# A vision tower of two layers: sort batches of 160 keys, earlier weight loads and another order of VectorE's and ScalarE's work

**Profile.** One profiled execution on the slowest core, in us unless ns is written; L12 is line 12 of the kernel. 1 busy time (PEld: TensorE's weight loads), 2 busy tenths in 40 slices (PEclk: granted clock), 3 DMA queues, 4 the chain that ended last, 5 costly groups with the idle time before them and its releaser, 6 DMA issues. The chain is left out here.

```text
span 934.4 us, 10924 instructions
## 1 busy us (share of the span) xinstructions
PE 467.4 (50%) x3581; PEld 363.8 (39%) x3581; DVE 606.8 (65%) x2312; ACT 214.8 (23%) x450; POOL 212.3 (23%) x214
## 2 busy tenths in 40 slices
PE   5955675756048775577589987414003990000000
PEld 5744675635037111346368867403002680000000
DVE  4999699847684997439468775537975123240687
ACT  2346957036120232001200010103000420000121
POOL 0000000000000000000100000047777777735704
PEclk9997787877557898779786775557555875555555
DMA  8000000011000000000100000020111111411102
GB/s 175 1 1 2 1 2 2 1 26 22 3 1 3 1 0 1 2 1 1 23 0 1 1 1 1 5 42 10 10 10 42 11 10 10 42 5 41 10 1 45
DMA packets 30786, 13.26 MB, mean 14 GB/s; under 512 B 25321, under 2 KB 30057, under 8 KB 30449
## 3 DMA queue, kind: packets, MB, share of 16 engines
q1 hardware_dynamic: 21664, 9.04, 3.9%
q0 software_dynamic: 6144, 2.37, 3.6%
q10 hardware_dynamic: 2904, 0.98, 0.7%
HBM read 8.48 MB, written 3.90 MB: 13 GB/s over the span
## 5 line engine op out<-in xcount | busy, mean ns | idle before, releaser
L1960 POOL DMA_INDIRECT gathered<-node_table,list_src_i x160 | 161.4, 1009 | 50.5 <-issue 50.5
L461 PE MATMUL bank<-dst_one_hot 128*128 128x128 bf16 x1024 | 73.6, 247 | 51.9 <-DVE dst_one_hot L529 31.2
L461 PEld LDWEIGHTS bank<-dst_one_hot 128*128 128x128 bf16 x1024 | 72.4, 113 | 53.4 <-DVE dst_one_hot L529 32.0
L529 DVE TENSOR_SCALAR dst_one_hot<-dst_hi 128x256 bf16<-128x256 bf16 x512 | 76.5, 416 | 10.2 <-PE bank L461 9.5
L404 ACT ACTIVATE dst_one_hot<-dst_lo,sign_edges 128x256 bf16<-128x256 bf16 x192 | 77.7, 506 | 16.4 <-PE bank L461 16.4
L2002 PE MATMUL bank<-e_w,e_hidden 128*128 128x64 f32 x256 | 38.7, 327 | 74.9 <-DVE expert_out L2320 73.7
L2002 PEld LDWEIGHTS bank<-e_w,e_hidden 128*128 128x128 f32 x256 | 37.9, 240 | 78.2 <-DVE expert_out L2320 73.9
L529 DVE TENSOR_SCALAR dst_one_hot<-dst_lo 128x256 bf16<-128x256 bf16 x320 | 47.6, 425 | 0.0
L2168 DVE SCALAR_TENSOR_TENSOR bank<-list_node_one_hot,node_rows_own,bank 128x192 f32<-128x192 bf16 x124 | 43.3, 419 | 1.1
L876 PE MATMUL bank<-z_then_h,e_w 64*64 64x512 f32 x128 | 24.1, 833 | 34.2 <-DVE res_and_probs_t_then_h2w L1285 34.2
L2320 DVE TENSOR_TENSOR expert_out<-bank,e_b 128x512 f32<-128x512 f32 x16 | 11.0, 691 | 45.4 <-PE bank L2002 45.3
(11 more groups left out here) (424 smaller groups left out, 1087.2 us busy)
## 6 DMA issues: line engine op xcount, KB each, us to landing
gathered<-node_table,list_src_i POOLq DMA_INDIRECT x160, 2.5
segment_table<-segment_rows SPq DMA_DIRECT2D x3, 768.0 KB, 3.4
dst_one_hot<-in_L_ffn_edge_index SPq DMA_DIRECT2D x2, 1024.0 KB, 7.1
out_dram<-edge_keys_then_tokens SPq DMA_DIRECT2D x4, 256.0 KB, 2.6
images<-in_x SPq DMA_DIRECT2D x2, 441.0 KB
images<-in_x ACTq DMA_DIRECT2D x2, 441.0 KB
e_w<-in_L_ffn_W SPq DMA_DIRECT2D x6, 128.0 KB, 2.6
node_rows<-segment_table,segment_end_i POOLq DMA_INDIRECT x32, 2.4
```

Source lines behind the costliest of these rows:

```text
L461: ins = pe.matmul(G.bank[0][:, 0:P], hot[u][:, b, 0:64, i:i + PAIR], hot[u][:, b, 64:P, i:i + PAIR], start=False, stop=True, skip_group_ch ...
L529: ins = dve.tensor_scalar(hot[q % 2][:, :, at + v, :], x, float(v), None, ALU.is_equal)
L1960: pool.indirect_dma_start(Gt[:, j, :], None, A["table"], bass.IndirectOffsetOnAxis(ap=G.src_i[:, j:j + 1], axis=0)).then_inc(gat[g // per_ ...
```

**Starting point.**

| what | us |
| --- | --- |
| time, median of 3 (range) | 933.8 (933.78 to 935.32) |
| profiled execution / its span | 936.23 / 934.4 |
| VectorE busy in the span | 606.8 (65%) |
| TensorE busy in the span | 467.4 (50%) |
| ScalarE busy in the span | 214.8 (23%) |
| first one-hot of the counting stage | 35.35 |
| last copy of the counts, on VectorE | 188.40 |
| first matmul of the attention | 195.03 |
| first iota of the attention stage | 196.25 |
| sort of the keys, first and last operation | 209.79 to 234.22 |
| first sum of the experts' layer norm | 438.44 |

**Reference program.**

```python
h = _L0_tok_ref(x, L0_tok_W, L0_tok_b)                        # two Haar levels, resize to 8x8, 7 maps @ W + b
h = _layernorm(h + _L0_attn_ref(h, Q, K, V))                  # softmax attention, 64 tokens an image
h = _layernorm(h + _L0_ffn_ref(h, Wr, ...))                   # 8 experts, gates from the mean over images
h = _layernorm(h + _L1_attn_ref(h, E, Dx, Dy))                # scan over 64 steps
h = _layernorm(h + _L1_ffn_ref(h, W_gat, ..., edge_index))    # edge softmax over src -> dst, 4 experts, top 2
```

**Patch.** Five things, in the two functions named above. Batches hold 160 keys instead of 256, and the optional rounds and their branches go (longer lists go through more batches). The weights of attention and experts of layer 0 are loaded in the first stage, and the column weights take the place of the images. The sort comes ahead of the scores, all bin one-hots and the rank counts ahead of the rows' sums, and four look-ups stand among the gate's operations. In the experts' loop one block of places is made in each of the last ten steps, and sent two steps later. ScalarE makes the first two blocks of signs before the embedding's copies 0 and 4, and 28 signs a stretch instead of 24, VectorE 36 one-hots of the low part instead of 40.

```diff
@@ constants
-SIGNS = 24
+SIGNS = 28
 HOTS = 64 - SIGNS
-SORTED = 256
-SHIFT = SORTED.bit_length() - 1
+SORTED = 160
 RB = SORTED // 16
+BATCHES = -(-EW // SORTED)
-ALWAYS = 10
-ASKED = ((10,), (11, 12), (13, 14, 15))
-SENT = 16 * ALWAYS
+SENT = SORTED
...
@@ tokens_and_counts
-        X = st.sb("images", [IMG, B, IMG])
+        X = st.sb("images_then_col_weights", [IMG, B, IMG])
-        Wj = st.sb("col_weights", [IMG, 8 * NOP, D])
+        Wj = X[:, :, :].rearrange("h b w -> h (b w)")[:, 0:8 * NOP * D].rearrange("h (q d) -> h q d", d=D)
...
                 sp.dma_start(G.ident[:, :], A["c_ident"]).then_inc(c_in, 16)
+                G.a0.load(A, sp)
+                G.e0.load(A, sp)
...
+                act.wait_ge(rows_mm, 2)
                 for k in range(4):
                     act.wait_ge(wj_mm, k + 1)
                     act.copy(Wj[:, 8 * k:8 * k + 8, :], G.bank[4 + k][0:IMG, :]).then_inc(wj_kept, 1)
...
                 for j in range(8):
-                    if j == 4:
-                        signs_of(0)
+                    if j % 4 == 0:
+                        signs_of(j // 4)
                     act.wait_ge(h_mm, j + 1)
...
-                for q in range(1, NS):
+                for q in range(2, NS):
                     signs_of(q)
...
+class Attention0Weights:
+    def __init__(self, st):
+        self.Q, self.K = st.sb("q_w", [D, D]), st.sb("k_w", [D, D])
+        self.IV = st.sb("ident_v", [P, 2 * D])
+        self.other = st.sb("other_image", [P, P])
+        self.loaded = st.sem("attn0_params_in")
...
@@ attention0_sort_and_experts0
-        LOOKED, MADE = ALWAYS, SENT // SEND
-        out_bank = (6, 7, 2, 3)
+        AHEAD, MADE = 4, SENT // SEND
+        out_bank = (6, 2, 3, 4)
...
@@ SyncE
-                sp.dma_start(Qw[:, :], A["L0_attn_Q"]).then_inc(par_in, 16)
...
-                w.load(A, sp)
...
@@ TensorE
-                pe.wait_ge(ln0.x_ready, 2)
...
+                for j in range(RB):
+                    count_round(j, early)
+                add(zero, zero).then_inc(rank_mm, 1)
+
                 pe.wait_ge(folded, 1)
+                pe.wait_ge(ln0.x_ready, 1)
...
-                m, n = batch_rounds(G, pe)
-                for j in range(ALWAYS):
-                    count_round(j, early)
-                for js in ASKED:
-                    with pe.If(m - early * RB > js[0]):
-                        for j in js:
-                            count_round(j, early)
-                add(zero, zero).then_inc(rank_mm, 1)
...
-                    if n >= LOOKED + 4:
-                        send(n - LOOKED - 4)
+                    if n >= N + 2 - MADE:
+                        send(n - N - 2 + MADE)
                 out(NG - 1)
-                send(N - LOOKED - 3)
+                send(MADE - 1)
                 to_tokens(NG - 1)
-                for q in range(N - LOOKED - 2, MADE):
-                    send(q)
...
@@ ScalarE
+                w.roots(act)
                 act.wait_ge(g_mm, 1)
...
-                w.roots(act)
                 ln0.scalar(act, G.ln_eps[:, 0:1])
...
@@ VectorE
+                w.constants(dve)
+                sort_batch(f0)
                 for g in range(NG):
                     dve.wait_ge(s_mm, g + 1)
...
-                sort_batch(f0, 0)
-                w.constants(dve)
                 w.fold(dve, G.ident)
                 dve.sem_inc(folded, 1)
...
                 bins(o)
+                for j in range(RB):
+                    one_hots(o, j)
+
+                dve.wait_ge(s_exp, NC)
+                oa.then(dve.reciprocal(rinv[:, :], rsum[:, :]))
...
                 ln0.sum_ready_for_act(dve)
-                one_hots(o, 0)
-                one_hots(o, 1)
+                parts_of_keys(o)
                 ln0.scale(dve)
...
-                one_hots(o, 2)
+                ranks_counted(o, early)
+                look_up(o, 0)
                 dve.wait_ge(log_mm, 1)
...
-                asked_one_hots(o, early)
-                parts_of_keys(o)
-                ranks_counted(o, early)
...
-                    if n_e < LOOKED:
-                        look_up(o, n_e)
-                    if n_e == LOOKED:
-                        asked_rounds(o, early, lambda j: look_up(o, j))
+                    if n < RB - AHEAD:
+                        look_up(o, n + AHEAD)
+                    if n == RB - AHEAD:
                         ranks(o)
                         largest_bin(f)
-                    if n_e == LOOKED + 1:
-                        make(0)
-                        make(1)
+                    if n == N - MADE + 1:
                         sizes(f)
-                    if n_e > LOOKED + 1:
-                        make(n_e - LOOKED)
+                    if n >= N - MADE:
+                        make(n - N + MADE)
...
                 residual(NG - 1)
-                for q in range(N - LOOKED, MADE):
-                    make(q)
                 ln1.vector(dve)
```

More of the change, by code:

```diff
@@ L308, in tokens_and_counts @@
     with stage(nc, G) as st:
-        X = st.sb("images", [IMG, B, IMG])
+        X = st.sb("images_then_col_weights", [IMG, B, IMG])
+        assert 8 * NOP * D <= B // 2 * IMG
         two = st.sb("col_ops_then_rows_done", [IMG, 8 * NOP * IMG])
@@ L519, in _ @@
                 o.then(dve.tensor_scalar(G.rounds[:, :], r_i[:, :], 4, None, ALU.logical_shift_right))
[L520 to L523, removed]
+                o.then(dve.tensor_copy(near_max[:, :], G.rounds[:, :]))
+                o.then(dve.tensor_scalar(near_max[:, :], near_max[:, :], 1.0 / RB, -1.0 / RB - 0.45, ALU.mult, ALU.add))
+                o.then(dve.tensor_copy(G.full_batches[:, :], near_max[:, :]))
+                o.then(dve.tensor_copy(near_max[:, :], G.full_batches[:, :]))
+                o.then(dve.tensor_scalar(near_max[:, :], near_max[:, :], 1.0, None, ALU.add))
+                o.then(dve.tensor_copy(G.batches[:, :], near_max[:, :]))
                 def one_hots(q):
@@ L571, in _ @@
                 o.then(dve.tensor_copy(G.n_far[:, :], G.bank[1][:, 0:NC]))
-def batch_rounds(G, eng):
-    return (eng.value_load(G.rounds[0:1, 0:1], min_val=1, max_val=EW // 16),
-            eng.value_load(G.batches[0:1, 0:1], min_val=1, max_val=EW // SORTED))
 def scatter_round(G, A, pool, j, scat):
@@ L591, in rounds_to_scatter @@
     return (eng.value_load(G.scatter_rounds[0:1, 0:1], min_val=0, max_val=EW // 16),
-            eng.value_load(G.batches[0:1, 0:1], min_val=1, max_val=EW // SORTED))
+            eng.value_load(G.batches[0:1, 0:1], min_val=1, max_val=BATCHES))
 def scatter_last_batch(G, A, pool, scat, rounds):
@@ L612, in wait_for_scatter, with load @@
                     pool.wait_ge(scat, 256 * (j - rounds[0] + 1))
+class Attention0Weights:
[4 more added lines that the diff above has]
+        self.loaded = st.sem("attn0_params_in")
+    def load(self, A, sp):
+        sp.dma_start(self.Q[:, :], A["L0_attn_Q"]).then_inc(self.loaded, 16)
+        sp.dma_start(self.K[:, :], A["L0_attn_K"]).then_inc(self.loaded, 16)
+        for u in range(2):
+            sp.dma_start(self.IV[rows_of(u), 0:D], A["c_ident"][0:D, 0:D]).then_inc(self.loaded, 16)
+            sp.dma_start(self.IV[rows_of(u), D:2 * D], A["L0_attn_VT"]).then_inc(self.loaded, 16)
+        sp.dma_start(self.other[:, :], A["c_other"]).then_inc(self.loaded, 16)
 class Experts0Weights:
@@ L703, in attention0_sort_and_experts0 @@
     with stage(nc, G) as st:
-        Qw = st.sb("q_w", [D, D])
-        Kw = st.sb("k_w", [D, D])
-        IV = st.sb("ident_v", [P, 2 * D])
+        IV, other, par_in = G.a0.IV, G.a0.other, G.a0.loaded
         IVs = st.sb("ident_v_sum", [P, 2])
@@ L715, in attention0_sort_and_experts0 @@
         HV = HVP[:, :].rearrange("p (c f) -> p c f", f=2 * D)
-        other = st.sb("other_image", [P, P])
         nmax = st.sb("neg_max", [P, NC])
@@ L721, in attention0_sort_and_experts0 @@
         R = st.sb("rows_sum", [P, NC, D])
-        par_in = st.sem("attn0_params_in")
         g_mm = st.sem("g_mm")
@@ L817, in full_batches @@
         def full_batches(eng):
-            return eng.value_load(G.full_batches[0:1, 0:1], min_val=0, max_val=EW // SORTED - 1)
+            return eng.value_load(G.full_batches[0:1, 0:1], min_val=0, max_val=BATCHES - 1)
         with nc.Block() as block:
@@ L921, in _ @@
                 for u in range(2):
-                    ins = pe.matmul(G.bank[0][rows_of(u), 0:D], Qw[:, :], Kw[:, :], start=True, stop=True,
+                    ins = pe.matmul(G.bank[0][rows_of(u), 0:D], G.a0.Q[:, :], G.a0.K[:, :], start=True, stop=True,
                                     skip_group_check=True)
@@ L1102, in _ @@
                 dve.memset(G.ln_eps[:, :], LN_EPS)
-                m, n = batch_rounds(G, dve)
                 early = full_batches(dve)
@@ L1110, in _, with sort_batch @@
                 e = Steps(dve, own_e)
[L1112 to L1142, removed]
+                def sort_batch(o):
                     o.then(dve.memset(sk[:, :], -1.0))
```

(65 more changed lines are left out.)

**Forecast.** VectorE was taken to bound both stages the change touches; 933.8 us less 14 (counting) and 27 (attention and experts) gave 893 us, within 879 to 908, with faster 0.94, same 0.02, slower 0.04.

**Outcome.** The edit saved 4.1% of the run time.

The changed kernel takes 896.5 us (median of 8, 892.8 to 898.7) against 934.1 us (median of 8, 933.4 to 935.7): ratio 0.959, 95% interval 0.9571 to 0.961. The span of the profiled execution goes from 934.4 to 896.4 us.

| stretch on VectorE | before, us | after, us | difference | forecast |
| --- | --- | --- | --- | --- |
| start to the attention stage's first operation | 189.21 | 175.11 | -14.1 | -14 |
| from there to the experts' first gating | 111.65 | 121.05 | +9.4 | -4 |
| first gating to the first sum of the experts' layer norm | 137.58 | 98.36 | -39.2 | -24 |
| from there to the end | 495.96 | 501.88 | +5.9 | 0 |

The account below looks back on a forecast made before the run.

Parts of the forecast that it names:

- The counting stage gains 14 us: Counting stage: four of 104 one-hots fewer save about 4.6 us; signs issued first remove VectorE's 9.5 us wait for TensorE.
- The first gating comes 4 us earlier within its stage: Attention and experts: experts' first gating some 4 us earlier within the stage, with four of ten look-ups behind it.
- a layer norm 8 us later: Attention and experts: sort, scores and all ten one-hot rounds before the rows' sums put layer norm about 8 us later.
- Branches dropped and weights loaded early help: Attention and experts: dropped branches (one 4.4 us wait) help; parameter wait goes, but VectorE starts no earlier, awaiting an iota.
- VectorE and TensorE take turns in the experts' last steps: Experts' end: places wait 6 us a step for sends that wait for gating, 11 to 15 us a step; change ends this.
- TensorE then sets the pace at about 7.4 us a step: Experts' loop after the change: TensorE's own 6.1 us a step plus outputs, about 7.4 us, should set the pace.
- The sum has no term for what follows the experts: Whole kernel: 933.8 - 14 - 27 takes only counting and the attention and experts stage; forecast after the experts' layer norm 0.
- The sum for the stage: Attention and experts: 108 us, six steps of 5, ten of 7.5, tail of 7 end at 222 us instead of 249.
- the way to the slower side: Sort delays softmax, TensorE slows to 12 us a step: loop costs 45 us more, about 938 us; slower 0.04.

**Why the prediction was right, and which of its steps were not.**

In the last steps of the experts' loop VectorE gates a step's output and then makes a block of one-hots of places in one of two buffers (a make); TensorE multiplies that block some steps later (a send), and the make two blocks on waits for that send, as it needs the buffer.

The main cause of the outcome is the opened ring of waits between these two engines: the stretch from the first gating to the layer norm fell from 137.6 to 98.4 us. In the changed kernel, sending each block four steps behind its make instead of two, and nothing else, made it 948.3 us instead of 896.5. The other large part is the counting stage, 14.1 us. About 9 us were lost between attention and experts and some 6 us after the experts, neither of which was foreseen.

*The counting stage gains 14 us: 9.5 us of VectorE's wait for TensorE, because ScalarE's signs came late, and 4.6 us of fewer one-hots.* Right. The stage ended 14.1 us earlier and the wait was gone; one of the eight stretches takes 14.3 us instead of 14.9, some 4.9 us in all. With only ScalarE's old order put back, VectorE waited 12.0 us again and the next stage began 11.5 us later.

*The first gating comes 4 us earlier within its stage, after a layer norm 8 us later.* This step missed: the gating came 9.4 us later within the stage. The layer norm's first sum came 13.3 us later (79.7 us into the stage against 66.3), in part because the iota released VectorE later (9.7 us into the stage against 7.5) and the rows' sums waited 2.8 us for the attention's output. And then VectorE waited 8.5 us for TensorE to turn the tokens. The sum counted only VectorE's work, and TensorE was overlooked: it has the 320 rank counts ahead of the turning, and could begin them only at 254.0 us, since the softmax, and so the attention's last matmuls, now follow the sort. Part of the lateness is the clock: these 64 matmuls took 13.8 us at a granted clock of 0.50, and 8.1 us before. With the sort after the scores again they took as long, but ended ahead of the one-hots, and TensorE began the counts at 239.1 us, the 8.5 us fell to 0.3, and the gating came 5.1 us earlier.

*Branches dropped and weights loaded early help.* Right in direction. Three waits that the profile puts down to VectorE's sequencer, behind branches (4.4, 2.8 and 2.1 us), became one of 1.3 us. The load ahead of time brought no start of VectorE forward, as forecast; the iota for which it waits came even later, 9.3 us into the stage (7.0 us before).

*VectorE and TensorE take turns in the experts' last steps, and sends two steps behind end that.* Right, and shown from both sides. In the kernel before, that one change alone took the time from 932.7 to 915.1 us. In the changed kernel, sends three steps behind cost next to nothing (898.8 us, 3.6 us of waits ahead of makes in all), and four cost 51.8 us (53.2 us of waits). The rest of the stretch's gain goes with makes that no longer stand behind the loop, which was not tried alone.

*TensorE then sets the pace at about 7.4 us a step.* This step missed in its size, and in part in its mechanism. A step measured 5.8 us, and this stretch gained 39.2 us where 24 were forecast: the six steps with look-ups alone took 30.7 us (30 forecast), the ten with a make and the tail together 67.7 us (82 forecast). Nor does TensorE set the pace alone: in the 49.3 us that hold the last eight steps it is busy for 47.2 us and VectorE for 46.5 us; in these steps VectorE waited 2.5 us in all for layer2, and TensorE 1.9 us for makes. The estimate for TensorE was made on the kernel before, where its clock in these steps was low: a layer2 of 1.98 us and a send of 4.52 us there are 1.09 and 2.81 us in the new loop, where the granted clock is 1.00 (0.74 before). In the turn-taking TensorE stood idle 4 to 6 us in every step for the gating, and then worked partly at 1.2 GHz; in the new loop its gaps are 1.5 us at most while the steps run. The Trainium skill, in "TensorE: Matmul & The Clock Gate", section "HAM oscillation — how this bites in real kernels", describes the same for waits on transfers: recurring idle gaps between bursts of matmuls throttle the array again, so that each burst starts slow. The traces of the loop agree, with waits for another engine in the place of transfers.

*The sum has no term for what follows the experts.* The instructions there did not change, but the stretch took 501.9 us instead of 496.0. All of it lies ahead of the first gather (186.2 us from the layer norm to there, against 179.7), where the same matmuls ran longer at a low granted clock (0.67 against 0.69 over this stretch; the turning of the normalised tokens took 3.7 us instead of 2.5). In the profiles of the other kernels, with the same code there, it took 490.3 to 501.8 us. What sets the clock's phases there was not tried and stays open.

The loop gave 15.6 us more than forecast, while the gating came 13.0 us later and the stretch after the experts took 5.9 us more: this nearly cancels, and that the 893 us forecast and the 896.5 us measured agree better than the steps do is luck. The sum for the stage has a slip of its own: 108 us and six steps of 5, ten of 7.5 and a tail of 7 us give 220 us and not 222. Of the way to the slower side that the prediction named (a late softmax, and 12 us a step under the added sends, 938 us) only the late softmax came true.

**What to carry to other kernels.**

When two engines hand blocks to each other through a few buffers inside a loop, write down for each wait which step of the other engine releases it, and what that step itself waits for; if the release stands behind work that needs the step just finished, the engines take turns, and one step less between a make and its send can be worth a great deal (49.5 us between four and three here). A duration of TensorE read from a stretch where it stands idle between bursts may be one at half clock, so that opening the ring gains more than the idle time. When work moves ahead on the busiest engine, follow also the engine that consumes it: its queue is in order, and what now stands in front of an urgent operation there can cost what was gained.

**What was not expected of the hardware.**

TensorE ran at half speed in the recurrence, the stage behind the experts, even while the trace shows it fed with hardly a pause. The timeline of TensorE in the changed kernel (L1527 and L1513 are two kinds of 128- and 256-wide matmuls):

```profile
448.63 3.78 PE L1527 MATMUL bank<-state_x 128*128 128x128 f32 x16 [0.93 <-DVEq L1666]
452.34 3.78 PE L1513 MATMUL bank<-step_rates,ident 32*128 32x256 f32 x8
456.05 3.78 PE L1527 MATMUL bank<-state_x 128*128 128x128 f32 x16
459.76 3.78 PE L1513 MATMUL bank<-step_rates,ident 32*128 32x256 f32 x8
463.47 3.78 PE L1527 MATMUL bank<-state_x 128*128 128x128 f32 x16
```

and in the kernel before (L1579 and L1565 are the same two):

```profile
491.33 3.78 PE L1579 MATMUL bank<-state_x 128*128 128x128 f32 x16 [0.93 <-DVEq L1718]
495.04 2.30 PE L1565 MATMUL bank<-step_rates,ident 32*128 32x256 f32 x8
497.28 2.05 PE L1579 MATMUL bank<-state_x 128*128 128x128 f32 x16
499.26 1.99 PE L1565 MATMUL bank<-step_rates,ident 32*128 32x256 f32 x8
```

In the changed kernel the granted clock from 447.0 to 467.5 us is 0.50 with TensorE busy for 19.57 of 20.50 us, and each group takes 3.78 us; in the kernel before, such groups take 2.30, 2.05 and 1.99 us from 495 us on. The Trainium skill's "TensorE: Matmul & The Clock Gate", section "What's actually happening", has it that the throttled state is the default and that activity releases it; in this stretch the trace does not agree, and the measurement decides. One program also varies by as much from one execution to another: with two-step sends alone in the kernel before, the profiled execution took 906.2 us and the other four 914.3 to 916.4 us. In the profiled one the stretch after the experts took 490.3 us; in which stretch the others took longer, no trace shows. So a few microseconds of difference between such kernels are better read from the stretch that was changed than from the time as a whole.
